# Window transposes one tile later, and a last stage cut into tiles of 4, 4, 4, 4, 3, 3, 3 buckets

**Profile.** One profiled execution on the slowest core, in us unless ns is written; L12 is line 12 of the kernel. 1 busy time (PEld: TensorE's weight loads), 2 busy tenths in 40 slices (PEclk: granted clock), 3 DMA queues, 4 the chain that ended last, 5 costly groups with the idle time before them and its releaser, 6 DMA issues.

```text
span 1214.5 us, 44536 instructions
## 1 busy us (share of the span) xinstructions
PE 1020.6 (84%) x18353; PEld 955.9 (79%) x18353; DVE 898.7 (74%) x3262; ACT 688.7 (57%) x1289; POOL 784.6 (65%) x817
## 2 busy tenths in 40 slices
PE   4684727999967996799999999987899998898896
PEld 3573527999967996799999999987898988895455
DVE  8678877888865785588787888876887888775514
ACT  2530005777755674577777777765677777773110
POOL 2777777777777777777777777777777777500000
PEclk9657557999987997899999999999899999997696
DMA  5571102213211321222312312140222111105170
GB/s 192 160 256 25 31 17 77 67 43 95 75 37 50 87 57 34 71 63 66 76 45 58 104 44 57 34 130 22 48 46 39 35 30 30 34 8 236 47 232 16
DMA packets 145305, 87.27 MB, mean 72 GB/s; under 512 B 79588, under 2 KB 142283, under 8 KB 144712
## 3 DMA queue, kind: packets, MB, share of 16 engines
q1 hardware_dynamic: 117996, 70.54, 20.0%
q0 software_dynamic: 25792, 13.26, 4.8%
q10 hardware_dynamic: 1308, 0.55, 0.2%
HBM read 39.93 MB, written 44.33 MB: 69 GB/s over the span
## 4 chain that ended last, share of the span: by engine, by line
POOL 51%; PE 20%; issue 18%; DVE 6%; ACT 2%; SPq 1%; DMA 1%; POOLq 0%; ACTq 0%; DVEq 0%
POOL placed L557 51%; PE bank L1352 3%; PE bank L1253 3%; PE bank L1257 3%; PE bank L1255 3%; PE bank L1282 1%; PE bank L1234 1%; DVE hot L961 1%; PE bank L1288 1%; ACT hid L658 1%; DVE hid L974 1%; DVE bank L969 1%; PE bank L1336 1%; PE bank L1327 1%; SPq L470 1%
## 5 line engine op out<-in xcount | busy, mean ns | idle before, releaser
L557 POOL DMA_INDIRECT placed<-rows,places x797 | 772.1, 969 | 261.7 <-issue 242.7
L961 DVE TENSOR_SCALAR hot<-number,tile 128x128 bf16<-128x128 uint16 x1800 | 345.5, 271 | 35.8 <-DMA tile<-placed 35.8
L1253 PE MATMUL bank<-V,hotT 128*128 128x128 bf16 x2700 | 301.2, 221 | 0.0
L1255 PE MATMUL bank<-U,hotT 128*128 128x128 bf16 x2700 | 300.7, 221 | 0.0
L1257 PE MATMUL bank<-Cw,rowT 128*128 128x128 bf16 x2700 | 300.4, 221 | 0.0
L969 DVE SCALAR_TENSOR_TENSOR bank<-bank,hid 128x512 f32<-128x512 f32 (+2 forms) x234 | 160.7, 687 | 147.8 <-ACT hid L658 142.8
L648 ACT ACTIVATE hotT<-bank 128x1024 bf16<-128x1024 bf16 (+2 forms) x234 | 230.7, 986 | 42.3 <-PE bank L1234 41.6
L664 ACT ACTIVATE hid<-bank 128x512 bf16<-128x512 f32 (+2 forms) x234 | 135.9, 581 | 174.1 <-DVE bank L969 171.8
L658 ACT ACTIVATE hid<-bank 128x512 bf16<-128x512 f32 (+2 forms) x234 | 137.4, 587 | 99.8 <-PE bank L1257 94.2
L1253 PEld LDWEIGHTS bank<-V,hotT 128*128 128x128 bf16 x2700 | 191.9, 99 | 0.7
L1255 PEld LDWEIGHTS bank<-U,hotT 128*128 128x128 bf16 x2700 | 191.2, 99 | 0.0
(11 more groups left out here) (210 smaller groups left out, 999.3 us busy)
## 6 DMA issues: line engine op xcount, KB each, us to landing
placed<-fill SPq DMA_DIRECT2D x9, 1600.0 KB, 12.6
tile<-placed SPq DMA_DIRECT2D x220, 64.0 KB
placed<-rows,places POOLq DMA_INDIRECT x797
blocks_out<-A SPq DMA_DIRECT2D x20, 490.0 KB
A<-blocks_out SPq DMA_DIRECT2D x4, 2450.0 KB, 13.4
blocks_out<-A SPq DMA_DIRECT2D x10, 540.0 KB
A<-blocks_out SPq DMA_DIRECT2D x2, 2700.0 KB, 14.2
ea_in<-in_edge_attr_dram SPq DMA_DIRECT2D x19, 184.0 KB
```

Of the source, the lines that this page charges most:

```text
L557: pool.indirect_dma_start(out=placed, in_=rows[:, m % RR, c, :], in_offset=None, out_offset=bass.IndirectOffsetOnAxis(ap=index, axis=0)).t ...
L961: ins = v.tensor_scalar(hot[:, k % RH, side, c, :], number[:, at:at + P], who, None, ALU.is_equal)
L1253: nc.tensor.matmul(to, hotT[:, k % 2, c * P:(c + 1) * P], V[:, j, t, :], start=c == 0 and t == 0, stop=False)
L1255: nc.tensor.matmul(to, hotT[:, k % 2, (n + c) * P:(n + c + 1) * P], U[:, i, t, :], start=False, stop=False)
```

**Old kernel.**

- median of 3 runs: 1213.09 us (1211.43 to 1213.33)
- the profiled execution: 1217.43 us, its span 1214.5 us
- busy share TensorE, VectorE, GpSimd, ScalarE: 84%, 74%, 65%, 57%
- mean granted TensorE clock: 0.896 of full speed
- chain that ended last, GpSimd placing rows (L557): 51% of the span
- the same chain, issue and TensorE: 18% and 20%

**Computes.**

```python
# layer 0: each of the E edges is used in both directions
flow_fwd = concat([x[dst], x[src], edge_attr], axis=1)          # x_f, x_p, edge
flow_bwd = concat([x[src], x[dst], edge_attr], axis=1)
h = relu(concat([flow_fwd, flow_bwd]) @ Wf1 + bf1) @ Wf2 + bf2
flow_total = segment_sum(h, concat([dst, src]), N)
x = layernorm(x + relu(flow_total @ Wn1 + bn1) @ Wn2 + bn2)
# layer 1: mean of the neighbours
neigh_mean = segment_sum(x[src], dst, N) / max(count(dst), 1)[:, None]
x = layernorm(x + relu(concat([x, neigh_mean], axis=1) @ W + b))
```

**Modification.** The transpose of a group's destination sums is placed one iteration later on TensorE and VectorE, with the waits that belong to it, while ScalarE's copy stays where it is; `sums` of a new group's first tile waits for that copy. A single home's 25 cells are cut as 4, 4, 4, 4, 3, 3, 3. The building of later batches of rows moves one tile later in a group. The number of tiles stays 234.

```diff
-TILES = [(s, j, min(NB, j + 4 // len(homes)) - j) for s, homes in enumerate(SUPERS) for j in range(0, NB, 4 // len(homes))]
+SIZES = {4: [1] * NB, 2: [2] * 12 + [1], 1: [4, 4, 4, 4, 3, 3, 3]}
+TILES = [(s, sum(SIZES[len(homes)][:t]), nj) for s, homes in enumerate(SUPERS) for t, nj in enumerate(SIZES[len(homes)])]
...
-            row_turn.setdefault(FIRST_OF[s] + min(tiles_here, 4) + n * max(0, tiles_here - 5) // max(1, until - first), []).append(m)
+            row_turn.setdefault(FIRST_OF[s] + min(tiles_here, 5) + n * max(0, tiles_here - 6) // max(1, until - first), []).append(m)
...
-        for k in range(NT + 3):
-            if k - 3 in LAST_OF:
-                add_window(LAST_OF.index(k - 3))
+        for k in range(NT + 4):
+            if k - 4 in LAST_OF:
+                add_window(LAST_OF.index(k - 4))
...
-            if k - 2 in LAST_OF:
-                pe.wait_ge(s_wina, LAST_OF.index(k - 2) + 1)
+            if k - 3 in LAST_OF:
+                pe.wait_ge(s_wina, LAST_OF.index(k - 3) + 1)
...
             if k >= 1:
                 pe.wait_ge(s_acc, k)
+            if k == FIRST_OF[s] and s:
+                pe.wait_ge(s_winc, s)
...
             pe.wait_ge(s_winc, s + 1)
-            pe.wait_ge(s_Ac, min(NT, LAST_OF[s] + 2))
+            pe.wait_ge(s_Ac, min(NT, LAST_OF[s] + 3))
...
-        for k in range(NT + 3):
+        for k in range(NT + 4):
             if k < NT:
                 turn(k)
-            if k - 3 in LAST_OF:
-                turn_window(LAST_OF.index(k - 3))
+            if k - 4 in LAST_OF:
+                turn_window(LAST_OF.index(k - 4))
```

**After the run.** New time over old: 0.9953, so close to no change.

The changed kernel takes 1208.14 us (median of 9 runs, 1205.18 to 1209.81) against 1213.09 us (9 runs, 1211.43 to 1214.41): a ratio of 0.9953, 95% interval 0.9944 to 0.9962, or 5.0 us less. The forecast was 1207 us. The two profiled executions lie further apart than the medians: the one after took 1205.18 us, the fastest of its nine, and the one before 1217.43 us, more than any of its nine.

A forecast was written before the change was run, and what follows sets the result against it. GpSimd bounds the loop up to 849.6 us, then the tile loop, with GpSimd still gating groups up to chunk 797. Savings 2.3 + 4.6 - 0.8 = 6.1 us give 1207 us, range 1203 to 1211.5 us.

The forecast's parts named there:

- the wait at 849.6 us: Last two-home group, waiting 9.22 us for a load behind chunk 643: savings of later transposes before it only lengthen this wait.
- 2.3 us of idle time: Single-home group of 24.83 us: the change removes TensorE's 1.21 us idle before the transpose and most of 0.95 us.
- eight groups at 2.3 us: Single-home groups in the tile loop: savings of 2.3 us each would be 18 us over eight, were GpSimd not gating.
- Only 2.3 us can be gained up to chunk 797: Group 16's one-hots can start at 1044.4 us, after chunk 797, against 1046.7 us before; this caps the gain there.
- GpSimd gates each group: Single-home groups: GpSimd goes on placing at 1.265 us a chunk, and each group has to wait for it.
- 2 x 2.3 - 0.8 us of drain: Behind chunk 797: two group changes save 2.3 us each, less about 0.8 us of later drain.
- the drain: End of the loop: the three-bucket last tile drains about 0.8 us later.
- The rival: Three-bucket tiles expose ScalarE's and VectorE's chain, groups 0.5 us longer, ending near 1217 us; slower overall was given 0.07.

**Why the prediction was right.**

The main cause of the measured 5 us, and of its being no more, is that GpSimd places rows at a pace of its own, 0.96 + 0.30 us a chunk, and gates the tile loop up to chunk 797 of 806, the last that the group before the last needs. With 14 of the 806 chunks left out, so that GpSimd is ahead, the changed kernel runs in 1200.03 us instead of 1208.14 us, while the kernel before, with the same 14 left out, stays where it was (1214.06 us against 1213.25 us). So the change holds 13 to 14 us, and 8 us of them were kept back by the gate.

The forecast of 1207 us had these steps. "With GpSimd ahead" means that pair of kernels without the 14 chunks.

- Up to the wait at 849.6 us, where the last group of two homes waits for a load behind chunk 643, nothing can be gained. The traces agree: that wait was 9.22 us before and 10.17 us after, with GpSimd ahead 8.0 us before and 11.4 us after, and the one-hots follow the start of the chunk at the same distance, 4.15 and 4.17 us.
- A group of a single home loses 2.3 us of idle time. This was a little too much: the two idle stretches that it was made of come to 1.21 + 0.95 = 2.16 us, and with GpSimd ahead the last groups went from 24.83 to 22.79 us, 2.04 us. But the groups that also build a batch of rows on VectorE gain less. For the ones that start at tiles 178, 185 and 192 the distance from TensorE's first work on one group to its first on the next fell only by 0.7 to 0.9 us, from 25.0 to 25.3 us down to 24.3 to 24.4 us; the one at tile 199, which builds a last batch of 9 chunks, fell by 1.1 us. The forecast's eight groups at 2.3 us, 18 us, were too many: from tile 165 to the end of the loop the change takes 12.4 us away with GpSimd ahead (254.7 to 242.3 us). The change puts the building next to the three-bucket tiles, which are shorter; with the transposes alone moved these three groups took 23.7 to 24.0 us. That the building is what costs them is inferred from which groups are long; it wasn't tried by itself. The gate hid it.
- Only 2.3 us can be gained up to chunk 797. The mechanism is right, the size a little off: the loop's way from tile 165 to tile 220, the first behind chunk 797, went from 197.12 to 195.76 us, 1.4 us. The slack, taken from GpSimd's own instruction rather than from its average pace, was 5.94 us from the start of chunk 797 to the one-hots before, less the 4.11 us that its DMA and the load take, 1.8 us, and GpSimd took 0.5 us longer between the two chunks in the trace after. The forecast's words that GpSimd gates each group don't hold: of the eight groups of a single home the ones that start at tiles 213 and 220 waited, 4.26 and 2.74 us, and the others did not.
- Behind it, 2 x 2.3 - 0.8 us of drain = 3.8 us. Measured 58.19 to 53.29 us, 4.9 us. The term that failed is the drain. From VectorE's first step on the hidden values of the last group to the last addition the kernel takes 21.07 us after, 22.03 us before: the three-bucket last tile cost nothing that can be seen, as the two tiles ahead of it are shorter too. With GpSimd ahead this whole stretch fell by 4.1 us (58.20 to 54.08 us), two times 2.04 us. The other 0.8 us belong to the gate: behind its wait of 2.74 us the group at tile 220 took 22.0 us from its first one-hots to those of the next, against 22.8 us without a wait, so a part of the wait was made up.
- The stretch behind the loop was taken as unchanged. It is 1.4 us shorter, 109.6 to 108.2 us. Its granted clock in the first 42 us is 0.59 of full speed after and 0.51 before, at the same work: the clock was at half of full speed (1.2 GHz) for 41.0 us before and for 34.1 us after. The lines show this, the first of the kernel before and the second of the changed one (us; busy of TensorE, its weight loads, VectorE, ScalarE, GpSimd; granted clock, DMA share, GB/s):

```profile
1105.76:1146.72 40.96, 35.00 (x105) 19.70 (x106) 24.32 (x47) 6.20 (x13) 0.00 (x0) 0.50 0.45 184
...
1099.89:1134.02 34.13, 29.80 (x92) 17.11 (x91) 19.42 (x41) 6.09 (x13) 0.00 (x0) 0.50 0.40 171
```

- All four kernels with the change or a part of it (the whole change with and without GpSimd ahead, the tiles alone, the transposes alone) show 108.0 to 108.2 us here, with 34.1 us at half speed, and the two without show 109.6 and 109.7 us, with 41.0 us at half speed. TensorE had run at full clock, 1.00, up to the loop's end before and after, and the clock fell 0.9 us behind the start of the last addition before and 5.8 us behind it after. What sets the moments of its fall and rise was not tried and stays open.
- The rival, that three-bucket tiles expose the chain of hidden parts and make groups 0.5 us longer: no. With only the tiles changed the kernel takes 1209.96 us, 3.3 us less, and the group at tile 220, where nothing gates, 23.85 instead of 24.83 us.

The traced differences behind tile 165 add up to 1.36 + 4.90 + 1.35 = 7.6 us, the medians differ by 5.0 us. The other 2.7 us can't be placed: one trace of each is one run, and runs of one kernel lie 3 to 6 us apart, with 4.6 us between the earliest and the latest start of chunk 643. So the gate and its place were forecast rightly, but that 6.1 us came so near to 5.0 us is in part luck: a drain that cost nothing and a shorter stretch behind the loop work against a cap that was smaller than forecast and these 2.7 us.

Both parts of the change, the later transposes and the new cut into tiles, fill the same slack. The transposes alone bring 5.5 us and the tiles alone 3.3 us; together they bring 5.0 us. Up to chunk 797 the transposes alone already stand at the gate (197.23 us from tile 165 to tile 220, where GpSimd took 196.7 us from chunk to chunk). Not all of the missing 3.8 us is slack: each of the three kernels has the shorter stretch behind the loop, 1.4 to 1.6 us, and it counts only once.

The Trainium skill, "Perfetto Trace Analysis", section "Identifying the Most-Contended Engine", advises to take up first the engine with the highest occupancy. Here that is TensorE with 84% (its weight loads 79%), and GpSimd with 65% was the gate. From tile 165 up to chunk 797 it was 94% against 76% in the changed kernel (184.42 and 148.81 of 195.76 us), so the trace does not agree for that stretch. The Trainium skill, in the section "Optimization Strategy" of the same page, says that the most-contended engine can change from regime to regime. By busy time it does not change here, as TensorE is the busiest in each stretch of the loop; what changes is which engine sets the time, GpSimd up to chunk 797 and the tile loop behind it.

**What to carry to other kernels.**

Two engines that run side by side at nearly the same pace have a slack at each point where they meet, and it is this slack, not the idle time removed, that bounds a gain ahead of the last meeting. List the meeting points, take the slack at each, and count savings in full only behind the last one that binds. Two savings that fill one slack are worth less together than the sum of what each brings alone.

**What the runs showed of the hardware.**

GpSimd's indirect DMAs of 128 rows went on at 0.96 us and mostly 0.30 us between them in every trace, whether TensorE was waiting or not. The row for one ends before its data are there: the one at 1036.65 us in the changed kernel is 0.97 us long, its DMA landed after 2.11 us. How long the landing takes varies: for the same chunk it was 2.75 us with the transposes alone moved and 3.50 us with only the tiles changed. The Trainium skill, "Perfetto Trace Analysis", section "DMA Instruction — SWDGE (GPSIMD)", says that the profiler's end of such an instruction is the end of descriptor generation and not that of the data's movement; the trace agrees in so far as the landing came 1.1 us after the row's end.

A wait at the gate was followed by a lower clock too. TensorE stood idle for 3.41 us inside the changed loop, and 1.0 us after it had gone on its granted clock fell to half of full speed for 3.4 us. With only the transposes moved it stood idle for 5.20 us, and the clock fell within this time, for 6.8 us. With GpSimd ahead there was no such idle time behind the wait at tile 165, and no such fall until the loop had ended.

The other thing not expected is the clock behind the loop: 0.51 of full speed over 42 us in both kernels without the change, 0.59 in all four with the change or a part of it, worth 1.5 us on average, though the code there is the same.
